# The order of GpSimd's score subtractions in a two-layer transformer kernel

**Trace summary.** The page is one execution under the profiler, slowest core; times in us unless marked ns, Lnnn a source line. Parts: engine busy times, 40 slices in busy tenths (PEclk is TensorE's granted clock), DMA queues, the critical chain, the costliest instruction groups (busy, mean ns, idle before and its releaser), DMA issues.

```text
span 607.9 us, 15587 instructions
## 1 busy us (share of the span) xinstructions
PE 491.3 (81%) x4316; PEld 397.1 (65%) x4316; DVE 447.2 (74%) x2510; ACT 347.7 (57%) x974; POOL 376.0 (62%) x450
## 2 busy tenths in 40 slices
PE   0637997979989989989989989973499999999910
PEld 0324765757667666667667767652399999999910
DVE  5365686879999999899899899976355666656625
ACT  1426555646566557556556655542188888888810
POOL 6125375667877878878878788866155546554520
PEclk9998997989999999999999999995599999999975
DMA  8689999998899889789779775001222222222249
GB/s 207 180 195 211 210 292 247 278 237 180 208 228 205 192 215 218 184 216 228 177 202 233 175 216 115 16 20 38 75 57 72 69 68 70 67 69 72 59 127 287
DMA packets 151069, 97.51 MB, mean 160 GB/s; under 512 B 13002, under 2 KB 143512, under 8 KB 150984
## 3 DMA queue, kind: packets, MB, share of 16 engines
q1 hardware_dynamic: 146136, 87.45, 60.1%
q0 software_dynamic: 4416, 8.87, 4.6%
q10 hardware_dynamic: 432, 0.21, 0.1%
HBM read 68.34 MB, written 28.68 MB: 160 GB/s over the span
## 4 chain that ended last, share of the span: by engine, by line
PE 33%; DVE 19%; DMA 10%; SPq 9%; issue 8%; POOL 6%; ACT 5%; DVEq 1%; POOLq 0%; ACTq 0%
PE s_ps L1427 6%; PE m L1440 5%; DMA y_scr<-y_g,dest_i 5%; DVE score L902 4%; PE t_ps L1282 4%; PE c_ps L1292 3%; SPq L419 2%; PE m L1360 2%; POOL score L523 2%; PE m L1405 2%; DMA k_st<-part_scr 2%; DMA part_scr<-qk_p 2%; SPq L371 2%; POOL y_scr L612 2%; DVE hot_b L1039 2%
## 5 line engine op out<-in xcount | busy, mean ns | idle before, releaser
L902 DVE CUSTOM_DVE_ANT_0 score<-s_ps,score 128x128 f32<-128x128 f32 x512 | 132.4, 279 | 43.6 <-PE s_ps L1272 43.3
L523 POOL TENSOR_TENSOR score<-score,top 128x512 f32<-128x512 f32 x128 | 132.5, 1036 | 14.6 <-DVE top L902 14.0
L612 POOL DMA_INDIRECT y_scr<-y_g,dest_i x72 | 78.0, 1084 | 75.9 <-ACT y_g L786 57.0
L661 ACT ACTIVATE prob<-t_ps 128x512 f32<-128x512 f32 x128 | 75.7, 591 | 26.1 <-PE t_ps L1282 25.9
L1282 PE MATMUL t_ps<-ident_r,score 128*128 128x128 f32 x512 | 83.6, 286 | 2.0 <-DVE gamma L876 2.0
L1427 PE MATMUL s_ps<-h_mt,score 128*128 128x128 f32 x576 | 78.8, 281 | 3.7 <-ACT h_mt L772 3.7
L778 ACT ACTIVATE hid<-s_ps,score 128x128 f32<-128x128 f32 x288 | 81.6, 373 | 0.2 <-PE s_ps L1427 0.2
L1189 DVE COPY score<-w_e 128x1156 f32 x72 | 55.8, 775 | 31.9 <-issue 31.6
L1440 PE MATMUL m<-score,hid 128*128 128x128 f32 x576 | 77.1, 278 | 0.3 <-ACT hid L778 0.3
L1427 PEld LDWEIGHTS s_ps<-h_mt,score 128*128 128x128 f32 x576 | 71.7, 196 | 5.7 <-ACT h_mt L772 5.7
L540 POOL DMA_INDIRECT rows_scr<-row,slot_i x64 | 64.0, 1000 | 16.6 <-issue 15.6
(11 more groups left out here) (193 smaller groups left out, 1056.3 us busy)
## 6 DMA issues: line engine op xcount, KB each, us to landing
score<-in_bias_dram SPq DMA_DIRECT2D x64, 512.0 KB, 8.7
part_scr<-qk_p SPq DMA_DIRECT2D x64, 192.0 KB
q_st<-part_scr SPq DMA_DIRECT2D x16, 512.0 KB
k_st<-part_scr SPq DMA_DIRECT2D x32, 256.0 KB
rows_in<-rows_scr SPq DMA_DIRECT2D x72, 69.0 KB, 1.8
part_scr<-qk_p SPq DMA_DIRECT2D x32, 128.0 KB
w_e<-in_exp_w_dram SPq DMA_DIRECT2D x16, 256.0 KB, 4.3
score<-y_scr SPq DMA_DIRECT2D x6, 512.0 KB, 7.0
```

The costliest lines, as they stand in the source:

```text
L523: nc.gpsimd.tensor_tensor(sl, sl, top[:, n.ring(2), 4 * c:4 * c + 4].unsqueeze(2).broadcast_to((P, 4, P)), ALU.subtract).then_inc(g_sub, 1)
L612: nc.gpsimd.indirect_dma_start(y_scr[:, :], bass.IndirectOffsetOnAxis(ap=dest_i[:, n.ring(4):n.ring(4) + 1], axis=0), y_g[:, n.ring(4)], N ...
L661: nc.scalar.activation(prob[:, c % 2], t_ps[c % 2][:, :], ACT.Exp).then_inc(a_exp, 1)
L902: ins = nc.vector.tensor_tensor_reduce(score[:, n.ring(4), h, :], s_ps[c % 2][:, k * P:(k + 1) * P], score[:, n.ring(4), h, :], 1.0, -3.4e ...
```

**Starting point.**

| | before |
|---|---|
| median of three runs | 610.18 us |
| the profiled execution, its own time | 609.87 us |
| its span in the trace | 607.9 us |
| granted TensorE clock, mean | 0.942 |
| busy: TensorE, VectorE, ScalarE, GpSimd | 81%, 74%, 57%, 62% |

**Reference program.**

```python
# layer 0, for each of the 32 batches
x = _ln(src) * (1.0 + scale) + shift
q, k, v = ...                                   # x @ Wq + bq and so on, 16 heads of 8
scores = jnp.einsum('bhqd,bhkd->bhqk', q / math.sqrt(HEAD_DIM), k) + attention_bias
scores = jnp.where(src_mask, -jnp.inf, scores)
probs = jax.nn.softmax(scores, axis=-1)
x = x + (ctx @ Wo + bo)                         # ctx = probs @ v, heads joined
h = _ln(x) * g2 + beta2                         # the second norm
x = x + _gelu2(h @ W1 + b1) @ W2 + b2
# layer 1
h = norm(x) * ln_g + ln_b                       # the third norm, over the features
h = norm over the tokens of a batch * gamma + beta   # the fourth norm
gates, idx = top_k(softmax(h @ router_w), 2)    # 8 experts
y = sum over the two experts of gate * (relu(h @ exp_w1 + exp_b1) @ exp_w2 + exp_b2)
return x + y
```

**Modification.** In a slot GpSimd's four subtractions each move one place forward: chunk 2 of a batch is no longer at the start of the next slot but between the second norm's power and the fourth's; chunk 3 takes chunk 2's place at the start of the next slot; nothing is left between the third norm's power and the third part or the scatter; chunk 1 stands right behind chunk 0, ahead of the second norm's power.

```diff
@@ -543,7 +543,7 @@
 
             def slot(s):
                 if s.batch(1):
-                    sub(s.batch(1), 2)
+                    sub(s.batch(1), 3)
                 n = s.batch(3)
                 if n:
 
@@ -554,21 +554,20 @@
                     pool.wait_ge(v_x3, 4 * n.v + 4)
                     nc.gpsimd.tensor_tensor(rs_3[:, n.ring(2):n.ring(2) + 1], mv_3[:, n.ring(2), 1:2], m_half[:, 0:1],
                                             ALU.pow).then_inc(g_r3, 1)
-                if s.batch(1):
-                    sub(s.batch(1), 3)
                 if not s.odd and s.pair(2):
                     third_part(s.pair(2))
                 if s.batch(7):
                     scatter(s.batch(7))
                 if s.batch(0):
                     sub(s.batch(0), 0)
+                    sub(s.batch(0), 1)
                 n = s.batch(2)
                 if n:
                     pool.wait_ge(v_x2, 4 * n.v + 4)
                     nc.gpsimd.tensor_tensor(rs_2[:, n.ring(2):n.ring(2) + 1], mv_2[:, n.ring(2), 1:2], m_half[:, 0:1],
                                             ALU.pow).then_inc(g_r2, 1)
                 if s.batch(0):
-                    sub(s.batch(0), 1)
+                    sub(s.batch(0), 2)
                 n = s.batch(4)
                 if n:
                     pool.wait_ge(v_statt, 3 * n.v + 3)
```

**Effect.** Slower: a run takes 2.5% more time than it did.

The changed kernel took 624.89 us (median of four runs, 620.43 to 628.61); the kernel before took 608.30 us beside it. The ratio is 1.0246, with a 95% interval of 1.0181 to 1.0311: slower by 2.5%, where faster was forecast.

A forecast was written before the change was run, and what follows sets the result against it. No engine alone limits: waits chain through VectorE in even slots, TensorE in odd. 0.6 us over about twelve even slots makes 7, odd slots some 0.3 each; TensorE takes part back, leaving 5 to 6: 604.5 us, range 598.5 to 610.5.

The forecast's parts named there:

- GpSimd's long instructions hold VectorE's steps: In the slots: VectorE's small steps wait on something shared that GpSimd holds; even-slot one-hot steps took 0.60 and 0.90 us.
- the two small one-hot steps of the routing: VectorE, even slots: second shrinks from 0.9 to 0.2 us, first may grow 0.1; odd slots: first saves some 0.3.
- the subtractions' readiness: TensorE in the slots: no row shows it waiting long for a subtraction, so this is not the change's worth.
- a subtraction in GpSimd's wait for the second norm's variance: GpSimd: the moved subtraction fills its 1.18 us wait for that variance and costs little there.
- the cost of chunk 0 and chunk 1 in one block: GpSimd's 2 us block runs over VectorE's GELU and norm steps: some 0.3 us per slot, only as a counter-case.
- the strongest way to the other side: Block delays second norm's power: 9 us over 30 slots, giving 613 us; slower by over 1% had chance 0.08.
- moved the third part forward in the even slots: GpSimd, even slots: without chunk 3's subtraction, about 1.0 us, ahead, it runs about 198.5 to 199.6, over the first one-hot step only.

**Why the prediction was wrong.**

- The main cause of the slowdown: in every second slot of the steady stretch VectorE's third-norm step z, 0.34 us of work, took 2.85 us, because it was issued during the second of GpSimd's two scatter DMAs and could not get through before both subtractions behind it, chunk 0 and chunk 1, had ended. With only a wait between the two subtractions, which made the two 0.12 us longer, z fell to 1.85 us and the kernel to 0.9995 of the one before (0.9959 to 1.0031), against 1.0246 (1.0181 to 1.0311) for the change. With only z's form changed, so that GpSimd did not hold it, the changed kernel took 0.9877 (0.9833 to 0.9921) of the time before, while that form in the kernel before gave 0.9992.
- The prediction said that GpSimd's long instructions hold VectorE's steps, and that this decides: right. The Trainium skill says in "SBUF — State Buffer", section "Who interferes with whom", that GpSimd and VectorE share a pair of ports, which VectorE's `tensor_scalar` can take for a whole instruction, but not in the form that also writes out its accumulator. The traces agree on the form: z was held to 2.85 us in the first and took 0.40 at the same place in the second. But they show a hold longer than one instruction: z waited through a DMA instruction and two subtractions.
- It said that the two small one-hot steps of the routing would shrink, and that this would take 0.6 us off every even slot and some 0.3 off every odd one, 5 to 6 us in all: right for the even slots, where it makes its gain. They went from 11.66 to 11.02 us. In the odd slots the first one-hot step did shrink, from 0.54 to 0.17 us, but nothing was gained by it: with z's hold gone an odd slot takes 10.79 us, as before. The whole gain, 1.2% with z's hold gone, is 7.5 us of 612.74, a little more than forecast.
- It said that the subtractions' readiness does not matter to TensorE, and that a subtraction in GpSimd's wait for the second norm's variance costs little there: right. From 140 to 340 us no wait of TensorE for GpSimd is listed in either kernel, and GpSimd still waited 0.54 us or more for that variance in every slot (1.18 or more before), so the power was never late.
- The step that failed is the cost of chunk 0 and chunk 1 in one block. The forecast of 604.5 us had no term for it; it stood only as the strongest way to the other side, at some 0.3 us a slot, or 9 us. It was to hold VectorE's GELU and norm steps and push the second norm's power behind the variance. The power was never pushed back. A norm step was held, but far longer: z, 2.5 us more in every odd slot. The hold made a pair of slots 2.2 us longer (23.98 against the 21.8 of the same order with z not held), where 0.3 a slot makes 0.6.
- What was overlooked is that the scatter moves too. The prediction moved the third part forward in the even slots when chunk 3's subtraction left the place before it; in the odd slots the scatter stands there, and it came 0.99 us earlier. z, freed of the hold on the one-hot step before it, came only 0.43 us earlier, so it slid from the 0.30 us gap between the two scatter DMAs (1.05 us behind the start of the first) into the second one (1.61 us behind it). With chunk 1's subtraction moved alone, the block of two stood behind the scatter too, but the scatter kept its place and z its 0.35 us; that kernel lost 0.5% (1.0021 to 1.0076), with the first norm's step, 1.47 us instead of 0.60, as the step that grew. With chunk 3's subtraction moved alone, the scatter kept its place as well, and the kernel gained 1.2% (0.9851 to 0.9910).
- A second term was missing: TensorE's clock. Behind its wait of 1.89 us for z (0.84 before), the granted clock fell in four of seven pairs of slots, to 0.57 over 4 us in one of them. Those four took 24.34 us in the mean, the three with a clock of 1.00 took 23.50, so the clock is 0.48 of the 1.53 us that a pair lost. With the gap, where TensorE waited 0.89 us, the clock stayed at 1.00.
- What stays open: why the clock fell behind some of the long waits and not behind others of the same length, and what the scatter's earlier place would cost with a single subtraction behind it; no run had that.

**What to carry to other kernels.**

Where GpSimd and VectorE share work, look not only at how long each GpSimd instruction is but at how long GpSimd runs without a gap, and at which SBUF-to-SBUF step of VectorE can be issued meanwhile: here a 0.34 us step was held for the rest of a whole block, 2.85 us. When an instruction leaves its place, everything behind it on its engine moves forward; ask for each of these what it will now meet, and not only for the one the change was made for. Measure the moves of a reordering apart: here one alone was 1.2% faster, one alone 0.5% slower, and the whole 2.5% slower. And a short wait between two GpSimd instructions can be worth far more than it costs: here 0.12 us in a slot against the whole 2.5%.

**What the runs showed of the hardware that was not expected.**

- A VectorE step that waits does not always get its turn when a GpSimd instruction ends. z, issued during a scatter DMA that ended at 195.00, stayed held through two subtractions with 0.02 us and nothing between them; a gap of about 0.12 us between the two subtractions, made by a wait, was enough to let it in. But the second-norm step, of the same form, did get in at the end of a subtraction with a small power right behind it. Timeline of the changed kernel:

```profile
202.59 1.03 POOL L523 TENSOR_TENSOR score<-score,top 128x512 f32<-128x512 f32 x1
202.77 0.93 DVE L987 TENSOR_SCALAR n<-resid,mv,rs 128x128 f32<-128x128 f32 x1
...
203.58 0.54 POOL L574 TENSOR_TENSOR rs_t<-mv_t,m_half 128x1 f32<-128x1 f32 x1
```

  It ended at 203.70, 0.08 us after the subtraction, while the power ran to 204.12. What decides between the two cases is open.
- The scatter's DMA instruction on GpSimd holds z but not the one-hot steps: the second of them, `hot_b`, took 0.16 us at 193.30, within the DMA of 192.70 to 193.74, and z took 0.43 us in the even slots of the kernel before, where it was issued 0.63 us into such a DMA. Under the subtractions and the third part the one-hot steps were held as well: in the kernel before `hot_b` took 0.98 us under the third part and 0.21 in the slots without it.
- VectorE's score steps, which take one input from PSUM, kept their 278 ns before and after the change.
